# Chunked state-space layer with a spline-weight FFN: dt and decays laid out by chunks, operand patterns written earlier, the last epilogue by chunk

### What is the reference?

```python
proj = hidden_states @ in_proj_w.T                     # gate 512 | x, B, C 768 | dt 32
x = silu(causal depthwise conv (4 taps) of x, B, C + conv_b)
dt = clip(softplus(dt + dt_bias), 0, 100);  A = -exp(A_log)
Ad = A * dt;  A_cum = cumsum(Ad) within a chunk
L = exp(segment sums of Ad, lower triangle)            # per head
G = C @ B.T;  M = G * L;  Y_diag = M @ (xs * dt)
states = (B * exp(A_cum[end] - A_cum)).T @ (xs * dt), carried from chunk to chunk
Y_off = (C @ states) * exp(A_cum)
y = (Y_diag + Y_off + D * xs) * silu(gate)
attn = rmsnorm(y) * norm_w @ out_proj_w.T
ffn = (silu(xn @ gate_w.T) * (xn @ up_w.T)) @ down_w.T
out = x + attn + ffn
```

### What was edited?

Three things are changed together. (1) dt, its logarithm parts, the cumulated decays and their exponentials are kept as 128 partitions (4 chunks of 32 heads) by 128 tokens; the dt projection is four 32-column products in f32, with no split of the weight; the decays are one scan, the parts and exponentials go to DRAM in 4 DMAs each, and the transposes to tokens are whole 128x128 ones. (2) `segr` gets a place of its own and `segl` takes the one after the early tiles, and GpSimd writes both during body 0 instead of at its end. (3) In the last body, gate, squares, output product, sum of squares and residual are done chunk by chunk within the steps, and all 32 products with G are VectorE's.

```diff
 
-def m_by_dve(k):
-
-    return sum(i not in POOL_M for i in range(k + 1))
+def pool_m(r):
+
+    return POOL_M if r < NST - 1 else ()
+
+
+def m_by_dve(r, k):
+
+    before = r * sum(i not in POOL_M for i in range(NQ * G))
+    return before + sum(i not in pool_m(r) for i in range(k + 1))
+
+
+def block_of(q):
+
+    return cols(q).start // P
 
...
-        dl = sb("dl", [R3, ST])
-        dw = sb("dw", [R3, ST])
-        acum = sb("acum", [R3, ST])
-        a3 = sb("a3", [R3, ST], BF16)
-        tt_f = sb("tt_f", [2 * HEADS, ST])
+        dz = sb("dz", [P, P])
+        de = sb("de", [P, P])
+        dl = sb("dl", [P, P])
+        dw = sb("dw", [P, P])
+        acum = sb("acum", [P, P])
+        a3 = sb("a3", [P, REP, P], BF16)
+        dt_half = sb("dt_half", [P, P])
+        to_end = sb("to_end", [P, P])
         res = sb("res", [P, NQ, HID])
         inter = sb("inter", [P, 2, ST])
         state = [sb(f"state{b}", [P, INTER]) for b in range(BATCH)]
...
+        segr = sb("segr", [P, NQ, 2, 4 * P], BF16)
+
         with ExitStack() as early:
+            basis = sb("basis", [P, WROW], c=early)
             raw_in = sb("raw_in", [P, KT, NIN], c=early)
...
             pcoef_t = sb("pcoef_t", [P, 3, P], c=early)
             wv = [sb(f"wv{i}", [P, RPP, SEG], c=early) for i in range(3)]
+        segl = sb("segl", [P, 4, 2, ST], BF16)
         lm = sb("lm", [P, XB, 4 * P])
         y = sb("y", [P, XB, ST])
-        tt = sb("tt", [P, NQ, 2 * HEADS])
+        tt = sb("tt", [P, 2, NQ, HEADS])
         gm = sb("gm", [P, NQ, P])
-        segr = sb("segr", [P, NQ, 2, 4 * P], BF16)
-        segl = sb("segl", [P, 4, 2, ST], BF16)
         e_sb = sb("e_sb", [P, XB, ST])
         xpad = sb("xpad", [P, 2, HEADS, 2 * HDIM])
...
             def spread(s):
 
                 sp.wait_ge(sm["parts_ready"], s + 1)
-                sp.dma_start(a_dram[s].rearrange("(p t) -> p t", p=R3), a3[:]).then_inc(sm["st_parts"], 16)
+                for q in range(NQ):
+                    rows = bass.AP(a_dram[s].tensor, q * P, [[ST, HEADS], [HEADS * ST, REP], [1, P]])
+                    sp.dma_start(rows, a3[HEADS * q:HEADS * (q + 1), :, :]).then_inc(sm["st_parts"], 16)
                 sp.wait_ge(sm["exp_acum"], s + 1)
-                sp.dma_start(e_dram[s].rearrange("(p t) -> p t", p=HEADS),
-                             dl[0:HEADS, :]).then_inc(sm["st_exp"], 16)
-                sp.wait_ge(sm["st_parts"], 16 * (s + 1))
-                sp.wait_ge(sm["st_exp"], 16 * (s + 1))
+                for q in range(NQ):
+                    rows = bass.AP(e_dram[s].tensor, cols(q).start, [[ST, HEADS], [1, P]])
+                    sp.dma_start(rows, dl[HEADS * q:HEADS * (q + 1), :]).then_inc(sm["st_exp"], 16)
+                sp.wait_ge(sm["st_parts"], 16 * NQ * (s + 1))
+                sp.wait_ge(sm["st_exp"], 16 * NQ * (s + 1))
 
...
 
+            def project_dt(s, B):
+
+                pj_free(s, B, "DT", 0)
+                bank = pj[pj_bank(B, "DT", 0)]
+                n = 0
+                for k in range(KT):
+                    for a in (xnt_h, xnt_l):
+                        for q in range(NQ):
+                            last = nc.tensor.matmul(bank[HEADS * q:HEADS * (q + 1), 0:P], wdt[:, k, :],
+                                                    a[:, k, cols(q)].bitcast(F32), start=(n == 0),
+                                                    stop=(n == 2 * KT - 1), skip_group_check=True)
+                        n += 1
+                last.then_inc(sm["pj_done"], 1)
+
             def down(a, w, banks, first, final, used):
...
-                    pe.wait_ge(sm["decay_ready"], NQ * s + NQ)
-                    for q in range(NQ):
-                        last = nc.tensor.matmul(pseg[0][:, q * 2 * HEADS:(q + 1) * 2 * HEADS], tt_f[:, cols(q)],
-                                                ident[0:2 * HEADS, 0:2 * HEADS], start=True, stop=True)
-                    last.then_inc(sm["tt_psum"], 1)
+                    pe.wait_ge(sm["decay_ready"], s + 1)
...
                 elif kind == "ET":
 
                     pe.wait_ge(sm["b_ready"], s + 1)
                     pe.wait_ge(sm["exp_acum"], s + 1)
-                    for q in range(NQ):
-                        end = cols(q).stop
-                        last = nc.tensor.matmul(pseg[1][:, q * HEADS:(q + 1) * HEADS],
-                                                dl[0:HEADS, end - 1:end].broadcast_to([HEADS, P]),
-                                                ident[0:HEADS, 0:HEADS], start=True, stop=True)
-                    last.then_inc(sm["et_psum"], 1)
+                    nc.tensor.matmul(pseg[1][:, 0:P], dl[:, P - 1:P].broadcast_to([P, P]), ident[:], start=True,
+                                     stop=True).then_inc(sm["et_psum"], 1)
                 elif kind == "XT":
                     pe.wait_ge(sm["et_ready"], s + 1)
                     pe.wait_ge(sm["u_ready"], CB * s + CB)
                     x_tok(0, pseg[1])
+
+            def out_last(r, q):
+
+                c, n = cols(q), block_of(q)
...
+                    pe.wait_ge(sm["pj_act"], N_ACT * NST)
+                    pe.wait_ge(sm["evac_done"], NST)
+                pe.wait_ge(sm["y_gated"], XB * r + q + 1)
+                for j in range(XB):
+                    last = nc.tensor.matmul(po_last[n // 2][:, n % 2, :], y[:, j, c], wo[:, j, :],
+                                            start=(j == 0 and n % 2 == 0), stop=(j == XB - 1), skip_group_check=True)
+                last.then_inc(sm["o_used"], 1)
+                pe.wait_ge(sm["sq_ready"], XB * r + q + 1)
+                for j in range(XB):
+                    last = nc.tensor.matmul(psum[0][:, n:n + 1], acc[:, q, j * P:(j + 1) * P], ones[:, 0:1],
+                                            start=(j == 0), stop=(j == XB - 1))
+                last.then_inc(sm["ss_psum"], 1)
 
...
                                              start=True, stop=True).then_inc(sm["s_psum"], 1)
+                        if g == 6 and q and not A:
+                            out_last(r, q - 1)
                         if g == 7 and q < NQ - 1:
                             pe.wait_ge(sm["s_ready"], NQ * r + q + 1)
                             x_tok(q + 1, pm)
+                if not A:
+                    yd(r, NQ * G - 2)
+                    yd(r, NQ * G - 1)
+                    out_last(r, NQ - 1)
+                    return
                 for kind, j in tail(PE_TAIL, A, B):
...
+                nc.scalar.activation(wdt[:], raw_in[:, :, NIN - R3:NIN - R3 + HEADS], ACT.Copy).then_inc(sm["in_dt"], 1)
...
                         act.wait_ge(sm["parts_ready"], s)
-                    nc.scalar.activation(dz[:], pj[pj_bank(B, "DT", 0)][0:R3, :], ACT.Identity,
+                    nc.scalar.activation(dz[:], pj[pj_bank(B, "DT", 0)][:, 0:P], ACT.Identity,
                                          bias=dtb[:]).then_inc(sm["pj_act"], 1)
...
+            def square_last(r, q):
+
+                if q == 0:
+                    act.wait_ge(sm["u_ready"], CB * NST)
+                act.wait_ge(sm["y_gated"], XB * r + q + 1)
+                nc.scalar.activation(acc[:, q, :].rearrange("p (j l) -> p j l", j=XB), y[:, :, cols(q)], ACT.Square,
+                                     scale=0.5).then_inc(sm["sq_ready"], 1)
+
+            def sum_last(r, q):
+
+                n = block_of(q)
+                act.wait_ge(sm["ss_psum"], r + q + 1)
+                nc.scalar.activation(ss_sb[:, n:n + 1], psum[0][:, n:n + 1], ACT.Copy).then_inc(sm["ss_ready"], 1)
...
+                    if not A and q and k < NQ * G:
+                        if g == 4:
+                            square_last(r, q - 1)
+                        if g == 7:
+                            sum_last(r, q - 1)
...
-                    if A and 0 <= t < NQ:
-
-                        c = slice(t * P, (t + 1) * P)
-                        nc.scalar.activation(tt_f[HEADS:2 * HEADS, c], acum[HEADS:2 * HEADS, c], ACT.Exp, scale=-1.0,
-                                             bias=acum[HEADS:2 * HEADS, c.stop - 1:c.stop]).then_inc(
-                                                 sm["decay_ready"], 1)
-                    if A and t == NQ:
+                        nc.scalar.activation(to_end[:], acum[:], ACT.Exp, scale=-1.0,
+                                             bias=acum[:, P - 1:P]).then_inc(sm["decay_ready"], 1)
                         nc.scalar.activation(dl[:], acum[:], ACT.Exp).then_inc(sm["exp_acum"], 1)
+                if not A:
+                    square_last(r, NQ - 1)
+                    sum_last(r, NQ - 1)
+                    return
                 for kind, j in tail(ACT_TAIL, A, B):
                     step(s, A, B, kind, j)
...
+
+            def gate_last(r, q):
+
+                c = cols(q)
+                dve.wait_ge(sm["y_sum"], NQ * r + q + 1)
+                for j in range(XB):
```

(164 more changed lines are left out.)

12 lines of the change are left out of this document (5 added, 7 removed).

### Where does the old version spend its time?

One profiled execution on the slowest core, in us unless ns is written; L12 is line 12 of the kernel. 1 busy time (PEld: TensorE's weight loads), 2 busy tenths in 40 slices (PEclk: granted clock), 3 DMA queues, 4 the chain that ended last, 5 costly groups with the idle time before them and its releaser, 6 DMA issues.

```text
span 942.2 us, 14331 instructions
## 1 busy us (share of the span) xinstructions
PE 823.2 (87%) x5257; PEld 563.4 (60%) x5257; DVE 673.5 (71%) x999; ACT 562.4 (60%) x1052; POOL 390.7 (41%) x329
## 2 busy tenths in 40 slices
PE   1989848999889997999889998999889997999775
PEld 1468624568556774568556775668556774568334
DVE  6268518886698748886689748886698748876555
ACT  1474237763867557763867447763867557763672
POOL 4052808522555038422565027522555038422342
PEclk9999959999999999999999999999999999999788
DMA  4343010030200320030200320030200310030100
GB/s 143 146 146 52 1 30 1 8 49 6 68 1 8 54 67 2 9 48 6 68 1 9 54 67 1 8 48 6 68 1 8 54 46 1 8 50 6 45 1 23
DMA packets 29590, 33.41 MB, mean 35 GB/s; under 512 B 7376, under 2 KB 24272, under 8 KB 29136
## 3 DMA queue, kind: packets, MB, share of 16 engines
q1 hardware_dynamic: 29520, 32.50, 14.6%
HBM read 23.81 MB, written 8.68 MB: 34 GB/s over the span
## 4 chain that ended last, share of the span: by engine, by line
PE 59%; DVE 25%; ACT 5%; issue 5%; POOL 4%; SPq 2%; DMA 1%; DVEq 0%; POOLq 0%; ACTq 0%
PE ps L552 24%; PE ps L560 14%; DVE acc L1076 8%; DVE lm L382 6%; PE ps L598 5%; PE ps L579 4%; PE ps L734 3%; PE ps L512 2%; PE ps L742 2%; ACT lm L897 2%; DVE inter L1099 1%; ACT lm L899 1%; PE ps L606 1%; DVE xnt_l L1087 1%; DVE res L1178 1%
## 5 line engine op out<-in xcount | busy, mean ns | idle before, releaser
L897 ACT ACTIVATE lm<-ps 128x512 f32<-128x512 f32 x256 | 152.0, 594 | 151.7 <-PE ps L579 150.9
L382 DVE TENSOR_TENSOR lm<-lm,gm 128x512 f32<-128x512 f32 x200 | 168.1, 843 | 71.0 <-ACT lm L899 70.9
L899 ACT ACTIVATE lm<-lm 128x512 f32<-128x512 f32 x256 | 161.6, 631 | 8.0
L1076 DVE SCALAR_TENSOR_TENSOR acc<-pre,cw,acc 128x512 f32<-128x512 f32 x144 | 158.1, 1098 | 8.1 <-ACT halo L852 8.0
L598 PE MATMUL ps<-lm,xpad 128*32 128x128 f32 x2048 | 109.9, 290 | 37.9 <-DVE y L1064 19.2
L382 POOL TENSOR_TENSOR lm<-lm,gm 128x512 f32<-128x512 f32 x56 | 75.8, 1354 | 137.9 <-ACT lm L899 137.9
L560 PE MATMUL ps<-wdn,inter 128*128 128x256 f32 x512 | 122.9, 383 | 0.0
L579 PE MATMUL ps<-segr,segl 128*128 128x512 bf16 x256 | 99.6, 395 | 23.5 <-DMA segr<-a_parts 16.0
L598 PEld LDWEIGHTS ps<-lm,xpad 128*32 128x32 f32 x2048 | 41.7, 109 | 126.8 <-issue 80.7
L811 ACT ACTIVATE th<-ps 128x512 f32<-128x512 f32 x96 | 57.1, 595 | 96.3 <-PE ps L552 94.6
L552 PE MATMUL ps<-xnt_h,wgu_h 128*128 128x512 f32 x256 | 111.5, 435 | 1.9 <-DVE wgu_l L1047 1.5
(11 more groups left out here) (170 smaller groups left out, 1451.2 us busy)
## 6 DMA issues: line engine op xcount, KB each, us to landing
e_sb<-e_rows SPq DMA_DIRECT2D x64, 128.0 KB, 5.2
xin<-in_hidden_states SPq DMA_DIRECT2D x16, 256.0 KB, 4.0
res<-in_hidden_states SPq DMA_DIRECT2D x16, 256.0 KB, 3.1
out<-res SPq DMA_DIRECT2D x16, 256.0 KB, 2.3
spline_w<-wv SPq DMA_DIRECT2D x3, 1032.0 KB, 4.9
segl<-a_parts SPq DMA_DIRECT2D x96, 8.0 KB
segr<-a_parts SPq DMA_DIRECT2D x96, 8.0 KB
raw_in<-in_in_proj_w SPq DMA_DIRECT2D x1, 1376.0 KB, 6.5
```

The source lines that it names most:

```text
L382: return eng.tensor_tensor(slot, slot, gm[:, k // G, :].unsqueeze(1).broadcast_to([P, 4, P]), ALU.mult)
L897: nc.scalar.activation(slot, pseg[k % 2][:], ACT.Relu).then_inc(sm["seg_read"], 1)
L899: nc.scalar.activation(slot, slot, ACT.Exp, scale=-1.0).then_inc(sm["l_ready"], 1)
L1076: ins = V.scalar_tensor_tensor(a, pre[:, j % 2, :, k:k + ST_B], cw[:, j, k:k + 1], a, ALU.mult, ALU.add)
```

### How long did it take before?

| what | value |
|---|---|
| time before, median of 3 | 941.44 us (940.93 to 946.51) |
| the profiled execution's own time, and its span | 943.97 us, 942.2 us |
| busy: PE, DVE, ACT, POOL | 823.2, 673.5, 562.4, 390.7 us |
| chain of waits, by engine | PE 59%, DVE 25%, ACT 5%, issue 5%, POOL 4% |
| GpSimd writes `segl` (memsets), then `segr` | 98.6 to 106.2 us, 107.72 to 114.7 us |
| SyncE issues the e_sb loads; the 24 row loads | 85.5 to 89.1 us; 114.75 to 128.7 us |
| granted clock of TensorE, 100 to 125 us; 125 to 150 us | 0.80; 0.72 |
| granted clock, 875 to 900 us; 900 to 920 us | 0.73; 0.91 |

### What happened to the run time?

Change in run time: -5.5%.

| what | before | after |
|---|---|---|
| time, median (lowest to highest) | 941.18 us (940.09 to 946.51) | 889.38 us (888.84 to 891.7) |
| ratio, 95% interval | | 0.9451 (0.9423 to 0.9478) |
| span of the profiled execution | 942.2 us | 889.9 us |
| first split of body 1 (ScalarE's `xnt_h`) | 132.0 us | 118.1 us |
| a steady body at full clock | 106.1 us | 99.8 us |

The kernel is 51.8 us faster. Of the 52.3 us between the two spans, 13.9 us lie ahead of body 1 and about 42 us in bodies 1 to 7, and 3.6 us are lost in the last body.

The account below looks back on a forecast made before the run. TensorE was taken to bound seven of nine bodies, not the two ends. Savings of 16 (patterns), 3 (clock), 9 (steady bodies) and 10 us (last epilogue) sum to 38: from 941.4 to 903 us, range 888 to 919.

Parts of the forecast that it names:

- the term of the largest part: Steady bodies, dt and decays on 128 partitions: seven bodies at 1.3 us saved on TensorE, 9 us.
- the terms of the other two: Early patterns at the first end, 16 us plus 3 us from the clock; chunked epilogue at the last end, 10 us.
- dt and decays on 128 partitions by 128 tokens: Steady bodies: 1.25 us a body saved on TensorE in transposing, dt projection even; seven bodies at 1.3 us, 9 us.
- mostly off the path: Steady bodies: VectorE, ScalarE and GpSimd lose several microseconds a body, mostly without effect on the kernel's time.
- The dt projection on 32 columns: Each body: four sets of eight matmuls at 0.36 us, 1.44 us in place of 1.41, so the price stays.
- the way to 966 us: All eight bodies: dt matmuls do not overlap, 9.3 us instead of 1.4, adding 63 us; slower by over 1% had 0.03.
- The two transposing steps: Each body on TensorE: 1.00 and 1.03 us for eight instructions each, left with two and four; 1.25 us saved.
- The patterns written early: Between body 0 and body 1: TensorE's wait for the last row of parts goes, 16 us, plus 3 us of clock.
- The gap of 16 us behind body 0: TensorE waited 16.01 us for the last row of parts, late because SyncE waited for GpSimd's patterns; 16 us taken away.
- patterns written before 60 us would hold up nothing: Body 0: with early patterns the 24 loads follow the e_sb loads, issued by 90, and land near 106 us.
- The 3 us expected from the clock: Behind the gap after body 0: the granted clock of 0.72 should recover in part, 3 us more.
- The last epilogue by chunk: Last body: of 16.4 us behind the last mask product about 6.5 remain, 10 us saved; nothing net within the loop.

### Why was the prediction right in sum and wrong in its parts?

The prediction was 903 us, from 941.4 less 38; the kernel takes 889.38, 1.4 us inside the low end of the range (888 to 919). The direction was right. That the time fell inside the range was luck in part: the term of the largest part was 33 us too small, and the terms of the other two were together 21 to 24 us too large.

- **Main cause: dt and decays on 128 partitions by 128 tokens, 41.8 us of the 51.8.** With this part alone the kernel took 897.4 us beside 939.3 on the same chip. The prediction gave it 9 us: it took TensorE for the bound of the steady bodies, counted the matmuls saved there, and held the microseconds taken from VectorE, ScalarE and GpSimd to be mostly off the path. That is the step that failed. At a granted clock of 1.00 before and after, a steady body went from 106.1 to 99.8 us, 6.3 us and not 1.3; GpSimd has 13.3 us less in it, VectorE 8.3 and ScalarE 3.6. VectorE was on the path: in a steady body of the kernel before it had 29.8 us of the chain of waits, 19.8 of them convolution taps and mask products, and in the changed kernel 4.5 us. These instructions have both inputs in SBUF, and GpSimd's dt work held them up: a tap that met no GpSimd instruction took 0.745 us, one that did 1.37. In a body they became 7.8 us shorter with their own work unchanged. Both signs stood in the trace before: VectorE with 25% of the chain, and a mean of 1098 ns for the taps.
- **What GpSimd's time cost, and what stays open.** The changed kernel with empty products on GpSimd that read SBUF, for about as long as the dt work it had lost, took 926.0 us, and with memsets, which only write, 908.5 us; only the reading ones lengthened VectorE's taps (1009 ns against 892). So the holding up needs the read. But these two runs do not split the 41.8 us: in them GpSimd itself had 16.6 to 18.3 us of a body's chain of waits, where in the steady bodies of the kernel before it had none, and their bodies ran at lower granted clocks (mostly 0.97 and 0.98). TensorE's dt projection and transposes became 1.8 us shorter, of 6.3 us a body; how the other 4.5 us divide between instructions no longer held up and the shorter dt work of VectorE and ScalarE stays open.
- **The dt projection on 32 columns.** Forecast as even at 1.44 us against 1.41; it took 1.08 us, 0.3 us less. Thirty-two of these matmuls took about as long as eight f32 ones of 128 moving columns on the whole array (1.05 us), so the four column groups do overlap, and the way to 966 us did not come. The two transposing steps went from 1.00 and 1.03 us to 0.33 and 0.22: 1.5 us a body saved, 1.25 forecast.
- **The patterns written early.** The gap of 16 us behind body 0 did close; SyncE issued the row loads right behind the e_sb loads, from 87.5 to 101.6 us, as forecast. But the kernel with this part and the first took 886.2 us beside 897.4 with the first alone, so this part gained 11.3 us and not 19. Body 0 itself became longer: its last transposes began at 116.0 in place of 113.5 us. The step that failed was that patterns written before 60 us would hold up nothing: one GpSimd instruction of 7.01 us held a VectorE add of 0.42 us for 6.23 us, and with it the first store of weights. With the same write in eight pieces body 1 began 6.1 us earlier and the kernel took 884.6 us. The 3 us expected from the clock did not show: body 1 had a mean granted clock of 0.97 before and after.
- **The last epilogue by chunk.** Forecast 10 us saved behind the loop and nothing net within it. Behind the last mask product it did save, but only 5.2 us (16.4 to 11.2): the last chunk's output product and sum alone took 5.3 us there. The loop grew from 48.2 to 57.9 us. On one chip, with the eight pieces in both, the old epilogue is 6.0 us faster (878.6 against 884.6 us). The step that failed was to call the loop even while naming that ScalarE would wait behind the new matmuls: in this body TensorE and ScalarE hand each other every step and there is no filling work. The new matmuls put 2.7 us into TensorE's order for each of three chunks, about 8 us (an estimate from one chunk's rows), of the 9.7 us by which the loop grew; the clock did not make it longer (0.82 before, 0.85 after in the loop). That the seven products taken from GpSimd have a part in it was not tried.

### What carries over to other kernels?

Compare the mean time of a VectorE instruction with that of the same instruction when GpSimd is idle, and see whether these instructions stand on the chain of waits, before calling GpSimd's work free. Lay small per-head work over all 128 partitions, since in these traces GpSimd's time went by elements per partition, and cut a long GpSimd instruction that reads SBUF into pieces when VectorE has short work beside it. An epilogue moved into a loop must go where the engines have slack: in this last stage, with no filling work, it went onto the path.

### What did the runs show of the hardware?

- GpSimd's time went by elements per partition: two-input instructions of 96x512 took 1.04 to 1.7 us, those of 128x128 in their place 0.40 to 0.83 us, and a scaling of 32 partitions by 512 took 1.94 us, between two scalar ones on 96 partitions (1.49 and 2.25 us).
- Eight GpSimd products of 512 elements a partition took 9.10 us where one of 4096 took 7.01: 0.3 us for each cut.
- A VectorE tap with both inputs in SBUF took 0.745 us alone and 1.37 us on average when a GpSimd instruction ran in the same time; 13 GpSimd memsets a body left the taps' mean at 832 ns (892 without them).
- Thirty-two f32 matmuls on 32-column groups with 128 moving columns took 1.08 us, as long as eight on the whole array (1.05 us); the six of 512 columns on 96 columns that they replaced took 1.41 us.
